# Zero products ahead of the first operands, and the last row blocks' bias, sums, squares and stores in a new order

## Chip, cores and metric

The kernel runs on the eight cores of one Trainium2 chip, each with its own slice of the tokens and without exchange between cores. The metric is the device time in microseconds of the slowest core.

## The reference

The input is 8192 tokens of width 2048. Cut to what matters:

```
q, k, v = x @ Wq.T, x @ Wk.T, x @ Wv.T            # 16 heads of 128
s = einsum('bshd,bsgd->bshg', q, k) / sqrt(128)   # among the heads of one token
x = layernorm(x + (softmax(s) @ v) @ Wo.T)
r = x @ base_w.T + base_b
gate = the two largest of softmax(x @ router_w.T), renormalised, 8 experts
x = layernorm(x + r + 2 * sum over experts of gate * (x @ A_e) @ B_e)   # rank 16
```

The second layer norm, over the 2048 columns of each token, is the last thing done; it needs the sum and the squares of a whole row.

## The kernel before

Each core has 1024 tokens. The five large products (Q, K, V, O and the base weight of the feed-forward layer, called MQ, MK, MV, MO, MF) are computed by a scheme with seven block products in place of eight (a Strassen form). Each block product is done for two column halves, so a large product has 14 phases (NPH), and a phase has four slices of the summed index. The program counter `t` runs over all 280 slices (NPAIR), and each engine walks over the same `t` with an order written out by hand.

To keep float32 precision each operand is split in two: ScalarE casts it to the rounded form (lines 690 for weights, 715 for activations), VectorE subtracts that from the original (lines 970 and 1055), and TensorE does three products per block (high x high, high x low, low x high). A slice is 24 products of 128x128 by 128x512 (line 524). Weights of slice `w` are cast when TensorE has finished slice `w - 2`, for there are two buffers; slices NPAIR-6, -5, -2 and -1 use a second pair (WX).

At the start SyncE loads the first weights and activations of slice 0 in two halves, then slices 1 to 3. ScalarE and VectorE split the first halves (lines 876 to 885, 1240 to 1249) and TensorE begins with them.

Accumulated phases are added from PSUM to the result quarters in SBUF (AC) by VectorE (`evict`, line 988). A row block `n` is 128 tokens by 2048 columns, seen as four column quarters `a` = 0 to 3. Blocks 8 to 11 are complete after phase 11 of MF; blocks 12 to 15 get their quarter 2 from phase 12 and their quarter 3 from phase 13, the last. The work for the norm of the output:

- Blocks 8 to 11: `row_sums` (line 1096, bias added to all 2048 columns with the sum accumulated), `deviations` (ScalarE, lines 789 and 793), `row_factors` (lines 1161, 1163), `scale_rows` (ScalarE, line 829), one store of 1 MB (line 408).
- Blocks 12 to 15, in three parts: `part_sums` and `part_squares(n, 0)` for quarters 0 and 1 in phases 10 and 11; `next_sums` (line 1120) and `part_squares(n, 2)` (line 806) for quarter 2; `last_sums` (line 1129) for quarter 3 straight from PSUM, `last_deviations` (ScalarE, lines 817 and 821), `last_normalise` (VectorE, line 1176, two halves). For block 15 ScalarE does the second half (`last_scale`, line 837). Stores of half a block (line 497) by SyncE, in the order of its queue.

The last phase runs block by block in TensorE: for each of the four row blocks all four slices and the low-rank product (line 602), then `last_mm` is raised. VectorE ends with, for `n` = 12 to 15, `parts_together(n)`, `last_sums(n)`, `last_normalise(n)`; ScalarE with `last_deviations` of the four and `last_scale`. The bias of quarter 3 of blocks 12 to 15 is added by one instruction (line 1319) at slice NPAIR-3.

Of the kernel before, what the change touches and what calls it, by code (L numbers as in the profile page):

```python
# [8 lines left out]
F32R = mybir.dt.float32r  # L9
# [79 lines left out]
MORE_SLOTS = (NPAIR - 6, NPAIR - 5, NPAIR - 2, NPAIR - 1)  # L89

# [3 lines left out]
def build_nc():  # L94
# [111 lines left out]
    with contextlib.ExitStack() as ctx:  # L206
# [29 lines left out]
        def xq(m, i, j, p=None):  # L236
# [14 lines left out]
              for n, o in enumerate((0, 0, 2048, 0, 0, 2048, 0, 2048))]  # L251
# [16 lines left out]
                  "next_sum", "next_sq", "last_sum", "last_dev", "last_nb", "act_nrm", "row_nb", "half_w", "half_x", "half_whi",  # L268
# [51 lines left out]
        def _(sync):  # L320
# [99 lines left out]
            for t in range(NPAIR):  # L420
# [66 lines left out]
                if m == MF and ph == 13 and s >= 1:  # L487
                    store_rows(8 + s - 1)
            store_rows(11)
            for n in range(12, 16):  # L490

                for a in (0, 2):
                    if (n, a) == (15, 2):
                        sync.wait_ge(S["act_nrm"], 5)
                    else:
                        sync.wait_ge(S["ln_nrm"], 8 + 2 * (n - 12) + a // 2 + 1)
                    sync.dma_start(out=d_out[first_token(n):first_token(n) + 128,
                                             a * 512:(a + 2) * 512].rearrange(
                        "p (a e) -> p a e", a=2), in_=rows(n)[:, a:a + 2, :]
                        ).then_inc(S[f"out{n - 8}"], 16)  # L500
            for n in range(8):
                sync.wait_ge(S[f"out{n}"], 16 if n < 4 else 32)
# [3 lines left out]
        def _(pe):  # L506
# [120 lines left out]

            for t in range(NPAIR):
# [47 lines left out]
        def _(act):  # L676
# [156 lines left out]
            def last_scale():  # L833

                act.wait_ge(S["last_nb"], 1)
                r = rows(15)[:, 2:4, :]
                act.activation(out=r, in_=r, func=AF.Identity, scale=RSTD[:, 7:8],
                               bias=PARTS[:, 19:20]).then_inc(S["act_nrm"], 1)
# [48 lines left out]
            for t in range(-1, NPAIR):  # L887
# [15 lines left out]
                for now in (False, True):  # L903
# [4 lines left out]
                    if now and SUMS_AT.get(t - 2, 0) >= 8:  # L908
                        scale_rows(SUMS_AT[t - 2])
# [19 lines left out]
                if m == MF and ph == 13 and s >= 2:  # L929
                    for n in ((12, 13), (14, 15))[s - 2]:  # L930
                        part_squares(n, 2)
            for n in range(12, 16):
                last_deviations(n)
# [11 lines left out]
        def _(dve):  # L945
# [220 lines left out]
            def last_normalise(n):  # L1166
# [7 lines left out]
                for a in ((0, 2) if n < 15 else (0,)):  # L1174
                    r = rows(n)[:, a:a + 2, :]
                    dve.tensor_scalar(r, r, LASTS[:, 12 + i:13 + i], RSTD[:, c:c + 1],
                                      op0=ALU.add, op1=ALU.mult).then_inc(S["ln_nrm"], 1)
# [59 lines left out]

            dve.memset(EPSV[:], EPS).then_inc(S["set_up"], 1)
# [12 lines left out]
            for t in range(-2, NPAIR):  # L1251
                f, s = t // 4, t % 4
                m, ph = f // NPH, f % NPH
                for w in SUMS_AHEAD.get(t, (t + 2,)):
                    weight_sum(w)
                for w in AHEAD.get(t, (t + 1,)):
                    if w == NPAIR - 1:

                        evict(f - 1, 0)
                    if w > 0:  # L1260
                        weight_low(w)
                if t == NPAIR - 4:
                    evict(f - 1, 1)
                    for n in (12, 13):
                        next_sums(n)
# [23 lines left out]
                if t in SUMS_AT:  # L1289
                    row_sums(SUMS_AT[t])  # L1290
# [22 lines left out]
                if t == NPAIR - 3:  # L1313
                    for n in (14, 15):
                        next_sums(n)

                    u4 = acc(3, 1).rearrange("p (b e) -> p b e", b=4)
                    dve.wait_ge(S["ev_dve"], evicted_dve(MF * NPH + 11))
                    dve.tensor_tensor(u4, u4, BIAS[:, 1536:2048].unsqueeze(1)
                                      .broadcast_to((128, 4, 512)), op=ALU.add)  # L1320
            for n in range(12, 16):
# [56 lines left out]
```

## Time and profile before

| | |
|---|---|
| timed runs, median (lowest to highest) | 1672.7 us (1671.8 to 1857.89) |
| profiled execution, its own time | 1673.01 us |
| its span, slowest core (core 3) | 1671.2 us |
| spans of the eight cores | 1669.0 to 1671.2 us |
| TensorE busy, products | 1646.4 us (99%) |
| TensorE busy, weight loads | 1357.2 us (81%) |
| VectorE busy | 1142.0 us (68%) |
| ScalarE busy | 643.4 us (38%) |
| DMA | 282.17 MB, mean 169 GB/s |

The profile is one execution, and its page shows the slowest core. Its own time is 1.8 us more than the span from the first to the last instruction. PE is TensorE (matmul), DVE VectorE, ACT ScalarE, SP SyncE, whose queue issues the DMAs. `L524` is line 524 of the kernel before. Matmuls are pipelined and their ends are modelled, so a busy share near 100% does not mean peak rate. Times of rows are microseconds from the start of the span of the core concerned, each core with its own zero.

### The profile page before, as it was taken

To read this page: it belongs to the slowest core of one execution; us is meant where nothing else is said; L and a number is where in the kernel's file an instruction comes from. 1 tells how busy PE (TensorE), PEld (TensorE's weight loads), DVE (VectorE), ACT (ScalarE), POOL (GpSimd) and SP (SyncE) were. 2 spreads that over 40 slices of the span, in tenths; PEclk is the share of its full clock that TensorE was granted. 3 is DMA by queue.
4 is the path that set the end of the run, shared out by engine and by line. 5 is a ranking of instruction groups with operands and counts; after the bars stand their busy time and mean duration, and the time that the engine had idled before them with its cause. 6 is when DMAs were issued, how large, how long until landed. Compare 5 with 4: busy or idle time off the path is not lost.

```text
span 1671.2 us, 23293 instructions; the slowest of 8 cores (1669.0 to 1671.2 us)
## 1 busy us (share of the span) xinstructions
PE 1646.4 (99%) x8456; PEld 1357.2 (81%) x8456; DVE 1142.0 (68%) x1194; ACT 643.4 (38%) x722; POOL 1.2 (0%) x5
## 2 busy tenths in 40 slices
PE   8999999999999999999999999999999999999996
PEld 6888888888888888888888888888888888878774
DVE  3587667557776766787686453988876538588776
ACT  3333323233332324344334545333335452323255
POOL 0000000000000000000000000000000000000000
PEclk9999999999999999999999999999999999999998
DMA  9474268746534878687347554443635324233525
GB/s 292 151 201 151 76 204 247 208 129 182 159 119 151 250 233 249 215 242 237 101 140 239 178 194 145 140 139 101 227 127 189 127 88 139 76 126 126 189 64 202
DMA packets 106704, 282.17 MB, mean 169 GB/s; under 512 B 8288, under 2 KB 41184, under 8 KB 105312
## 3 DMA queue, kind: packets, MB, share of 16 engines
q1 hardware_dynamic: 106592, 280.68, 52.7%
q8 instruction: 70, 1.15, 0.3%
q14 instruction: 42, 0.34, 0.1%
HBM read 247.09 MB, written 33.55 MB: 168 GB/s over the span
## 4 chain that ended last, share of the span: by engine, by line
PE 91%; DVE 4%; DVEq 1%; ACT 1%; issue 1%; DMA 1%; ACTq 0%; SPq 0%
PE PS L524 84%; PE PS L574 2%; PE PS L545 2%; PE PS L602 1%; DVE AC L988 1%; PE PS L558 1%; DVE SR L1055 1%; PE PS L536 1%; DMA XR<-xq 1%; ACT SR L715 1%; DMA MISC<-k_rows 1%; DVE TW L965 0%; DVE XR L1049 0%; DVE WH L970 0%; ACTq L803 0%
## 5 line engine op out<-in xcount | busy, mean ns | idle before, releaser
L524 PE MATMUL PS<-WH,SR 128*128 128x512 f32 x3936 | 917.5, 392 | 3.8 <-DVE WH L970 2.7
L524 PEld LDWEIGHTS PS<-WH,SR 128*128 128x128 f32 x3936 | 734.1, 188 | 161.9 <-issue 11.8
L524 PE MATMUL PS<-SR,WH 128*128 128x512 f32 x2688 | 613.6, 391 | 7.9 <-ACT SR L879 5.7
L524 PEld LDWEIGHTS PS<-SR,WH 128*128 128x128 f32 x2688 | 507.3, 189 | 113.9 <-issue 8.3
L690 ACT CAST WH<-TW 128x1024 fp32r<-128x1024 f32 x160 | 168.6, 1054 | 563.2 <-PE PS L524 537.6
L970 DVE TENSOR_TENSOR WH<-TW,WH 128x1024 fp32r<-128x1024 f32 x160 | 195.9, 1224 | 210.8 <-ACT WH L690 210.8
L970 DVE TENSOR_TENSOR WH<-WR,WH 128x1024 fp32r<-128x1024 f32 x115 | 140.7, 1224 | 261.6 <-ACT WH L690 261.3
L690 ACT CAST WH<-WR 128x1024 fp32r<-128x1024 f32 x115 | 121.0, 1053 | 356.3 <-PE PS L524 346.5
L1055 DVE TENSOR_TENSOR SR<-XR,SR 128x1024 fp32r<-128x1024 f32 x199 | 242.5, 1219 | 10.3 <-ACT SR L715 10.2
L715 ACT CAST SR<-XR 128x1024 fp32r<-128x1024 f32 x199 | 208.9, 1050 | 5.8 <-DMA XR<-xq 5.7
L965 DVE TENSOR_TENSOR TW<-WR,TW 128x1024 f32<-128x1024 f32 x160 | 194.9, 1218 | 6.0 <-DMA TW<-wv 3.2
L988 DVE TENSOR_TENSOR AC<-PS,AC 128x1024 f32<-128x1024 f32 x158 | 188.7, 1217 | 0.1
L545 PEld LDWEIGHTS PS<-MISC 128*128 128x128 f32 x256 | 31.0, 191 | 1.2
L574 PEld LDWEIGHTS PS<-MISC,XR 128*128 128x128 f32 x256 | 30.8, 190 | 0.6
L764 ACT COPY MISC<-AC 32x256 f32<-32x256 f32 x60 | 24.2, 404 | 17.9 <-PE PS L545 17.2
L545 PE MATMUL PS<-MISC 128*128 128x128 f32 x256 | 31.1, 275 | 0.0
L574 PE MATMUL PS<-MISC,XR 128*128 128x136 f32 x256 | 30.9, 279 | 0.0
L1040 DVE TENSOR_TENSOR XR<-XR 128x1024 f32<-128x1024 f32 x20 | 24.4, 1218 | 0.0
L1034 DVE TENSOR_TENSOR XR<-XR 128x1024 f32<-128x1024 f32 x20 | 24.4, 1218 | 0.0
L1044 DVE TENSOR_TENSOR XR<-XR 128x1024 f32<-128x1024 f32 x20 | 24.3, 1217 | 0.0
L1049 DVE TENSOR_TENSOR XR<-XR 128x1024 f32<-128x1024 f32 x20 | 24.3, 1216 | 0.0
L524 PE MATMUL PS<-WX,SR 128*128 128x512 f32 x96 | 22.6, 389 | 0.0
(112 smaller groups left out, 407.2 us busy)
## 6 DMA issues: line engine op xcount, KB each, us to landing
WR<-wk SPq DMA_DIRECT2D x56, 512.0 KB, 5.4
WR<-wv SPq DMA_DIRECT2D x56, 512.0 KB, 6.7
WR<-wo SPq DMA_DIRECT2D x56, 512.0 KB, 4.4
WR<-bw SPq DMA_DIRECT2D x56, 512.0 KB, 3.6
WR<-wq SPq DMA_DIRECT2D x55, 512.0 KB, 6.0
XR<-xq SPq DMA_DIRECT2D x39, 512.0 KB, 9.7
TW<-wq SPq DMA_DIRECT2D x16, 512.0 KB, 5.1
q_rows<-AC SPq DMA_DIRECT2D x8, 1024.0 KB, 6.7
```

The costliest lines, as they stand in the source:

```text
L524: inst = pe.matmul(out, stat, mov, start=(first and c == 0 and n == 0), stop=(last and c == 1 and n == 2))
L545: inst = pe.matmul(PS[:, bk * 512 + u * 128:bk * 512 + (u + 1) * 128], VT[b % 2][:, u * 128:(u + 1) * 128], BD[:, u * 128:(u + 1) * 128], ...
L574: inst = pe.matmul(bank(bk)[:, 0:136], XR[:, o:o + 128], LARW[:, kc * 136:(kc + 1) * 136], start=(kc == 0), stop=(kc == 15))
L690: act.copy(out=wslot(w, 0).bitcast(F32R), in_=w_source(w)).then_inc(S["w_hi"], 1)
L715: act.copy(out=slot(x, 0).bitcast(F32R), in_=s_source(x)).then_inc(S["s_hi"], 1)
L965: inst = dve.tensor_tensor(tsum(w), ring(w), tsum(w), op=ALU.subtract)
L970: dve.tensor_sub(wslot(w, 1).bitcast(F32R), w_source(w), wslot(w, 0).bitcast(F32R)).then_inc(S["w_lo"], 1)
L988: return dve.tensor_tensor(a, ps, b, op=ALU.add)
L1034: inst = dve.tensor_tensor(xq(m, 1, 0, p), xq(m, 1, 0, p), xq(m, 1, 1, p), op=ALU.add)
L1040: inst = dve.tensor_tensor(xq(m, 0, 0, p), xq(m, 1, 0, p), xq(m, 0, 0, p), op=ALU.subtract)
L1044: inst = dve.tensor_tensor(xq(m, 0, 1, p), xq(m, 0, 1, p), xq(m, 0, 0, p), op=ALU.subtract)
L1055: dve.tensor_sub(slot(x, 1).bitcast(F32R), s_source(x), slot(x, 0).bitcast(F32R)).then_inc(S["s_lo"], 1)
```

## The change

- VectorE first clears half a weight buffer (`zeros`); TensorE multiplies it with itself 22 times (NWARM) into banks 4 to 7 before its first real product, then raises `warm`. VectorE waits for `warm` before it writes that buffer in the split of slice 1.
- The bias of quarter 3 of blocks 12 to 15 is added in phase 11, slice 1. Since phase 11's eviction then carries it on to blocks 8 to 11, the bias of that quarter is cleared afterwards.
- `row_sums(11)` comes before the last two weight splits, `next_sums` of all four blocks right after the last evictions, `part_squares(n, 2)` of all four at slice NPAIR-3.
- `scale_rows(10)` and `(11)` come behind `last_deviations(12)` and `(13)` on ScalarE, and the stores of blocks 10 and 11 behind those of blocks 12 and 13 on SyncE.
- Block 15 is normalised and stored in four quarters: two by VectorE with stores from SyncE, two by ScalarE with stores from ScalarE.

The diff, without the hunk that adds `last_nrm`, `zeros` and `warm` to the list of semaphores:

```
@@ -88,6 +88,10 @@
 MORE_SLOTS = (NPAIR - 6, NPAIR - 5, NPAIR - 2, NPAIR - 1)
+NWARM = 22
+
+ROW_SCALES = {NPAIR - 5: 8, NPAIR - 4: 9}
+
 LATE_STORE = {(MV, 0): 2, (MV, 3): 3, (MV, 4): 3, (MV, 13): 2}
@@ -484,22 +488,20 @@
                     sync.wait_ge(S["s_lo"], s_group(MF, P6, 1) + 4)
                     sync.dma_start(out=LB_L1, in_=d_lb[:, 1024:2048]).then_inc(S["lb1_ld"], 16)
                     sync.dma_start(out=BIAS, in_=d_bb[:]).then_inc(S["bias_ld"], 16)
-                if m == MF and ph == 13 and s >= 1:
+                if m == MF and ph == 13 and s in (1, 2):
                     store_rows(8 + s - 1)
-            store_rows(11)
-            for n in range(12, 16):
-
-                for a in (0, 2):
-                    if (n, a) == (15, 2):
-                        sync.wait_ge(S["act_nrm"], 5)
-                    else:
-                        sync.wait_ge(S["ln_nrm"], 8 + 2 * (n - 12) + a // 2 + 1)
-                    sync.dma_start(out=d_out[first_token(n):first_token(n) + 128,
-                                             a * 512:(a + 2) * 512].rearrange(
-                        "p (a e) -> p a e", a=2), in_=rows(n)[:, a:a + 2, :]
-                        ).then_inc(S[f"out{n - 8}"], 16)
+            for k, (n, a, w) in enumerate([(12, 0, 2), (12, 2, 2), (13, 0, 2), (13, 2, 2),
+                                           (14, 0, 2), (14, 2, 2), (15, 0, 1), (15, 1, 1)]):
+
+                if (n, a) in ((13, 0), (14, 0)):
+                    store_rows(10 if n == 13 else 11)
+                sync.wait_ge(S["ln_nrm"], 9 + k)
+                sync.dma_start(out=d_out[first_token(n):first_token(n) + 128,
+                                         a * 512:(a + w) * 512].rearrange(
+                    "p (a e) -> p a e", a=w), in_=rows(n)[:, a:a + w, :]
+                    ).then_inc(S[f"out{n - 8}"], 16)
             for n in range(8):
-                sync.wait_ge(S[f"out{n}"], 16 if n < 4 else 32)
+                sync.wait_ge(S[f"out{n}"], 16 if n < 4 else 32 if n < 7 else 64)
         @block.tensor
@@ -625,6 +627,12 @@
                     {"score": scores, "av": attend, "lt": to_features, "lra": low_rank_in,
                      "gt": mid_transposed}[kind](n, at)
+
+            pe.wait_ge(S["zeros"], 1)
+            z = wslot(1, 1)[:, 0:512].bitcast(F32R)
+            for k in range(NWARM):
+                inst = pe.matmul(bank(4 + k % 4), z[:, 0:128], z, start=True, stop=True)
+            inst.then_inc(S["warm"], 1)
             for t in range(NPAIR):
                 f, s = t // 4, t % 4
                 m, ph = f // NPH, f % NPH
@@ -833,9 +841,15 @@
             def last_scale():
                 act.wait_ge(S["last_nb"], 1)
-                r = rows(15)[:, 2:4, :]
-                act.activation(out=r, in_=r, func=AF.Identity, scale=RSTD[:, 7:8],
-                               bias=PARTS[:, 19:20]).then_inc(S["act_nrm"], 1)
+                for a in (2, 3):
+                    r = rows(15)[:, a, :]
+                    act.activation(out=r, in_=r, func=AF.Identity, scale=RSTD[:, 7:8],
+                                   bias=PARTS[:, 19:20]).then_inc(S["last_nrm"], 1)
+                for a in (2, 3):
+                    act.wait_ge(S["last_nrm"], a - 1)
+                    act.dma_start(out=d_out[first_token(15):first_token(15) + 128,
+                                            a * 512:(a + 1) * 512], in_=rows(15)[:, a, :]
+                                  ).then_inc(S["out7"], 16)
             def take_features(k, bk):
                 n, j = LT_OF[k]
@@ -905,8 +919,8 @@
                         exponential(SM_AT[t - 1])
                     if now and t - 1 in SUMS_AT:
                         deviations(SUMS_AT[t - 1])
-                    if now and SUMS_AT.get(t - 2, 0) >= 8:
-                        scale_rows(SUMS_AT[t - 2])
+                    if now and t in ROW_SCALES:
+                        scale_rows(ROW_SCALES[t])
                     for u, bk, kind, n in BESIDE.get((m, ph), ()):
                         if (u + 2) // 4 == s and (u // 4 == s) == now:
                             {"score": take_scores, "av": take_attended, "lt": take_features,
@@ -926,11 +940,15 @@
                     gate_exponential(0 if ph == 1 else 1)
                 if m == MF and (ph, s) in ((10, 2), (10, 3), (11, 2), (11, 3)):
                     part_squares(10 + s + 2 * (ph - 10), 0)
-                if m == MF and ph == 13 and s >= 2:
-                    for n in ((12, 13), (14, 15))[s - 2]:
+                if t == NPAIR - 3:
+                    for n in range(12, 16):
                         part_squares(n, 2)
-            for n in range(12, 16):
-                last_deviations(n)
+            last_deviations(12)
+            scale_rows(10)
+            last_deviations(13)
+            scale_rows(11)
+            last_deviations(14)
+            last_deviations(15)
             last_scale()
@@ -1171,8 +1189,8 @@
                 if n == 15:
                     dve.tensor_tensor(PARTS[:, 19:20], LASTS[:, 15:16], RSTD[:, 7:8],
                                       op=ALU.mult).then_inc(S["last_nb"], 1)
-                for a in ((0, 2) if n < 15 else (0,)):
-                    r = rows(n)[:, a:a + 2, :]
+                for a in ((0, 2) if n < 15 else (0, 1)):
+                    r = rows(n)[:, a:a + (2 if n < 15 else 1), :]
                     dve.tensor_scalar(r, r, LASTS[:, 12 + i:13 + i], RSTD[:, c:c + 1],
                                       op0=ALU.add, op1=ALU.mult).then_inc(S["ln_nrm"], 1)
@@ -1235,6 +1253,7 @@
                 dve.tensor_tensor(mid, mid, l2.unsqueeze(3).broadcast_to((128, 4, 8, 16)),
                                   op=ALU.mult).then_inc(S["g_mid"], 1)
+            dve.memset(wslot(1, 1)[:, 0:512], 0.0).then_inc(S["zeros"], 1)
             dve.memset(EPSV[:], EPS).then_inc(S["set_up"], 1)
             dve.wait_ge(S["half_whi"], 1)
             dve.tensor_sub(wslot(0, 1)[:, 0:512].bitcast(F32R), ring(0)[:, 0:512],
@@ -1253,15 +1272,20 @@
                 m, ph = f // NPH, f % NPH
                 for w in SUMS_AHEAD.get(t, (t + 2,)):
                     weight_sum(w)
+                if t == NPAIR - 4:
+                    row_sums(11)
                 for w in AHEAD.get(t, (t + 1,)):
                     if w == NPAIR - 1:
                         evict(f - 1, 0)
+                    if w == 1:
+
+                        dve.wait_ge(S["warm"], 1)
                     if w > 0:
                         weight_low(w)
                 if t == NPAIR - 4:
                     evict(f - 1, 1)
-                    for n in (12, 13):
+                    for n in range(12, 16):
                         next_sums(n)
@@ -1286,7 +1310,7 @@
                     softmax_in(SM_AT[t])
                 if t - 1 in SM_AT:
                     softmax_out(SM_AT[t - 1])
-                if t in SUMS_AT:
+                if t in SUMS_AT and SUMS_AT[t] != 11:
                     row_sums(SUMS_AT[t])
                 if t - 1 in SUMS_AT:
                     n = SUMS_AT[t - 1]
@@ -1310,14 +1334,13 @@
                                       op=ALU.subtract).then_inc(S["lb_diff"], 1)
                 if m == MF and (ph, s) in ((10, 2), (10, 3), (11, 2), (11, 3)):
                     part_sums(10 + s + 2 * (ph - 10))
-                if t == NPAIR - 3:
-                    for n in (14, 15):
-                        next_sums(n)
+                if m == MF and (ph, s) == (11, 1):
                     u4 = acc(3, 1).rearrange("p (b e) -> p b e", b=4)
-                    dve.wait_ge(S["ev_dve"], evicted_dve(MF * NPH + 11))
                     dve.tensor_tensor(u4, u4, BIAS[:, 1536:2048].unsqueeze(1)
                                       .broadcast_to((128, 4, 512)), op=ALU.add)
+                    dve.drain()
+                    dve.memset(BIAS[:, 1536:2048], 0.0)
             for n in range(12, 16):
                 parts_together(n)
                 last_sums(n)
```

## Rows read from the trace of the kernel before

**Rows 1.** The view of all cores: span and mean granted clock of TensorE.
```profile
core 0: 1670.7 us, clock 0.997
...
core 3: 1671.2 us, clock 0.996
...
core 6: 1670.0 us, clock 0.997
```
**Rows 2.** Core 3, start, order of time: start us, us, engine, operation, count, [idle, releaser].
```profile
15.81 54.48 PE L524 MATMUL PS<-SR,WH 128*128 128x512 f32 x232 [2.16 <-DVE WH L970]
```
**Rows 3.** Core 3, one stretch: length, TensorE busy (matmuls), granted clock, DMA share, GB/s.
```profile
17.10:20.60 3.50, 3.50 (x10) 0.52 0.90 292
```
**Rows 4.** Core 0, the same view of the first products.
```profile
9.01:14.50 5.49, 5.49 (x13) 1.00 1.05 323
```
**Rows 5.** Core 0, VectorE at the start, order of time.
```profile
14.72 1.22 DVE L970 TENSOR_TENSOR WH<-WR,WH 128x1024 fp32r<-128x1024 f32 x1
...
24.08 1.23 DVE L970 TENSOR_TENSOR WH<-WR,WH 128x1024 fp32r<-128x1024 f32 x1 [2.61 <-ACT WH L690]
```
**Rows 6.** Core 3, VectorE at the start, order of time.
```profile
14.34 1.22 DVE L970 TENSOR_TENSOR WH<-WR,WH 128x1024 fp32r<-128x1024 f32 x1
...
24.40 1.22 DVE L970 TENSOR_TENSOR WH<-WR,WH 128x1024 fp32r<-128x1024 f32 x1 [3.30 <-ACT WH L690]
```
**Rows 7.** Core 6, TensorE and VectorE at the start, order of time.
```profile
15.90 8.44 PE L524 MATMUL PS<-SR,WH 128*128 128x512 f32 x36 [2.28 <-DVE WH L970]
...
22.86 1.23 DVE L970 TENSOR_TENSOR WH<-WR,WH 128x1024 fp32r<-128x1024 f32 x1 [1.97 <-ACT WH L690]
```
**Rows 8.** Core 3, TensorE in the last stage, order of time.
```profile
1636.38 2.90 PE L524 MATMUL PS<-WX,SR 128*128 128x512 f32 x12
...
1655.42 2.88 PE L524 MATMUL PS<-WX,SR 128*128 128x512 f32 x12
```
**Rows 9.** Core 3, VectorE in the last stages, order of time.
```profile
1594.63 1.23 DVE L970 TENSOR_TENSOR WH<-TW,WH 128x1024 fp32r<-128x1024 f32 x1 [1.55 <-ACT WH L690]
...
1631.65 1.23 DVE L970 TENSOR_TENSOR WX<-WR,WX 128x1024 fp32r<-128x1024 f32 x1 [0.64 <-ACT WX L690]
...
1634.16 1.22 DVE L970 TENSOR_TENSOR WX<-WR,WX 128x1024 fp32r<-128x1024 f32 x1
...
1637.85 2.29 DVE L1096 SCALAR_TENSOR_TENSOR AC<-AC,XR 128x2048 f32<-128x2048 f32 x1
...
1644.61 2.29 DVE L1319 TENSOR_TENSOR AC<-AC,XR 128x2048 f32<-128x2048 f32 x1
...
1648.53 0.69 DVE L1129 SCALAR_TENSOR_TENSOR AC<-PS,AC 128x512 f32<-128x512 f32 x1
...
1658.96 0.69 DVE L1129 SCALAR_TENSOR_TENSOR AC<-PS,AC 128x512 f32<-128x512 f32 x1
...
1663.42 0.69 DVE L1129 SCALAR_TENSOR_TENSOR AC<-PS,AC 128x512 f32<-128x512 f32 x1
...
1665.90 0.81 DVE L1176 TENSOR_SCALAR AC<-AC,LASTS,RSTD 128x1024 f32<-128x1024 f32 x1
```
**Rows 10.** Core 3, ScalarE in the last stages, order of time.
```profile
1636.32 2.09 ACT L829 ACTIVATE AC<-AC,NEGMU,RSTD 128x2048 f32<-128x2048 f32 x1
...
1642.84 4.08 ACT L829 ACTIVATE AC<-AC,NEGMU,RSTD 128x2048 f32<-128x2048 f32 x2
1647.00 0.72 ACT L806 ACTIVATE XR<-AC,PARTS 128x512 f32<-128x512 f32 x1
...
1650.59 0.72 ACT L817 ACTIVATE XR<-AC,PARTS 128x512 f32<-128x512 f32 x1
...
1666.08 1.24 ACT L837 ACTIVATE AC<-AC,PARTS,RSTD 128x1024 f32<-128x1024 f32 x1 [0.59 <-DVE PARTS L1172]
```
**Rows 11.** Core 3, two stretches of stores: busy of engines, clock, DMA share, GB/s.
```profile
1646.20:1651.90 5.70, 5.70 (x25) 4.36 (x24) 2.45 (x10) 4.89 (x12) 0.00 (x0) 1.00 0.99 367
1667.40:1670.50 3.10, 0.00 (x0) 0.00 (x0) 0.00 (x0) 0.00 (x0) 0.00 (x0) 0.50 0.90 336
```

More of the change, by code:

```diff
@@ L267, in build_nc @@
                   "lb_diff", "bias_ld", "last_mm", "part_sum", "part_sq",
-                  "next_sum", "next_sq", "last_sum", "last_dev", "last_nb", "act_nrm", "row_nb", "half_w", "half_x", "half_whi",
+                  "next_sum", "next_sq", "last_sum", "last_dev", "last_nb", "act_nrm", "row_nb", "last_nrm", "zeros", "warm", "half_w", "half_x", "half_whi",
                   "half_xhi", "half_wlo", "half_xlo"]
```

## Prediction

> **What bounds the kernel now.** I read the view of all cores first. The slowest core sets the metric: core 3 with 1671.2 us, then core 0 with 1670.7 and core 6 with 1670.0 [rows 1]. The profiled execution took 1673.0 us, so 1.8 us lie outside its span; the three timed runs have a median of 1672.7, 0.3 less. My sum runs against 1673.0. A run of this kernel tells 2% (33 us) from no change; all that follows is a few tenths of a per cent.
>
> Next, the timeline in order of time at the two ends. In between TensorE goes from product to product, and what remains is the time before it is fully fed and the time after its last product. A check that the middle adds nothing of its own: the second operand split of slice 3 (VectorE, L970, waiting for TensorE to finish slice 1) starts at 24.08, 24.40 and 22.86 on cores 0, 3 and 6 [rows 5 to 7], and span minus that is 1646.6, 1646.8 and 1647.1 us. Whatever a core loses before slice 3 it keeps to the end.
>
> The start. First products come in at half rate: 13 in 5.49 us on core 0, 0.42 us each [rows 4], against (2.90 - 0.17) / 12 = 0.23 in the last stage [rows 8]. The granted clock printed beside them is 1.00 all the same; I believe the spacing: that is 1.2 GHz, not 2.4. Slice 1 then starts when its operands are ready and slice 0 is through. On core 3 the split ends at 14.34 + 1.22 = 15.56 and the products start at 15.81, 0.25 later, after 2.16 us of idle [rows 2, 6]; then the granted clock falls to 0.52 for 3.5 us [rows 3]. On core 6 they start at 15.90, the clock stays, and slice 3's split comes 22.86 - 15.90 = 6.96 later [rows 7]. So core 3 should have been at 15.81 + 6.96 = 22.77 and was at 24.40: the fall cost 1.63 us. Core 0's operands were ready at 14.72 + 1.22 = 15.94, which allows 15.94 + 0.25 + 6.96 = 23.15; it was at 24.08. It lost 0.93 because slice 0, begun late and at half rate, was not through.
>
> The end. TensorE's last product ends at 1655.42 + 2.88 = 1658.30 [rows 8], but the last block's sum (L1129, which needs only that product and its turn) starts at 1663.42 [rows 9]. 5.1 us lie between. The wait is for the turn: blocks 12 to 15 go round between VectorE and ScalarE in 1663.42 - 1658.96 = 4.46 us each [rows 9], and the first of them starts only at 1648.53, when VectorE has added the bias of the last quarter (L1319, 2.29 us at 1644.61) and ScalarE the scaling of blocks 10 and 11 (4.08 us at 1642.84) and the squares (from 1647.00) [rows 9, 10].
>
> **The change part by part.**
>
> **Products of zeros.** VectorE clears 128x512 ahead of everything; no row clears so much, so 0.06 us (the one-element clear of this kernel) is one end and the 0.69 of a two-operand 128x512 pass [rows 9] the other; I take the upper. TensorE can begin at about 1.8. Twenty-two products: if the clock rises after 3.5 us (8 at half rate), they end at 1.8 + 3.5 + 14 x 0.23 = 8.5; if after 5.5 us as on core 0 (13 at half rate) [rows 4], at 1.8 + 5.5 + 9 x 0.23 = 9.4. Slice 0's 24 real products then take 24 x 0.23 = 5.5 and end between 14.0 and 14.9 where their operands allow, ahead of slice 1's earliest start on cores 0, 3 and 6 (16.19, 15.81, 15.90). The delay of the first real product on cores whose data comes early thus costs nothing; its cover is the wait for slice 1's operands. VectorE's new wait for the last zero product stands ahead of the split of slice 1 at 14.34 [rows 6], long after 9.4, so nothing queues behind it. Core 0 gains its 0.93 (1669.8), core 3 its 1.63 (1669.6) if its clock stays, core 6 nothing: it is now the slowest, 1670.0. Gain in the metric: 1.2 us.
>
> The Trainium skill (TensorE: Matmul & The Clock Gate, "What's actually happening") has half rate as the default, released by activity, and reports that the number of products at half rate differs between runs of one kernel. By it the burst could end a microsecond earlier or later, and a repeat may find core 3's fall on another core or on none.
>
> **Bias of the last quarter.** L1319 leaves the last stage (-2.29 us of VectorE) and goes into phase 11, slice 1, with a wait for its own writes and a clear of 512 columns (0.06 to 0.69). There it pushes the split at 1594.63 by 2.29 + 0.69 - 1.55 (idle ahead of it [rows 9]) = 1.4 us, so that it ends at 1597.3. Its cast had been released as TensorE began the slice before, 1.2 us ahead of the split, and a slice takes 24 x 0.23 = 5.5: TensorE wants it at 1594.63 - 1.2 + 5.5 = 1598.9. The cover is 1.6 us; gone, its excess would cost once. The wait on an earlier eviction goes with it and was free.
>
> **Row sums of block 11, sooner.** The 2.29 us pass at 1637.85 and its small followers (2.5 in all) move ahead of the last two weight splits, of which the first had idled 0.64 [rows 9]. The second ended at 1634.16 + 1.22 = 1635.38 and now ends at 1635.38 + 2.5 - 0.64 = 1637.2. TensorE wants it after six products of the slice before: 1636.38 + 6 x 0.23 = 1637.76 [rows 8]. Free by 0.5 us; past that every microsecond is TensorE's.
>
> **Sums and squares sooner.** All four next sums run together; VectorE is through by 1637.2 + 1.2 (an eviction half) + 4 x 0.62 = 1640.9. ScalarE ends the scaling of block 9 at 1638.41 and no longer idles for block 11's sum, whose deviations took 2.4 (sum out at 1637.85 + 2.5, scaling from 1642.84): 1640.8; four squares, 1650.59 - 1647.00 = 3.59 [rows 10], so 1644.4. L1129 of block 12 needs only the first of these and is done by then, so block 12's last squares come at 1644.4 instead of 1650.59. L1129 of block 13 (1658.96 - 4.46 = 1654.50) followed them by 3.9, so it comes at 1648.3, and block 15's turn at 1648.3 + 2 x 4.46 = 1657.2. That is before 1658.30. The last block now waits for TensorE, and its sum starts at about 1658.4 instead of 1663.42: 5.0 us. Scaling of blocks 10 and 11, 2.04 each, sits in ScalarE's gaps: from about 1646.0 and 1650.3, while its next squares (0.8 after their L1129) are due at 1649.1 and 1653.6. Their stores move behind those of blocks 12 and 13 on SyncE's queue; nobody but the end waits for them.
>
> **Last block in quarters.** Before, the halves end at 1666.71 and 1667.32 [rows 9, 10] and data flow from 1667.4 to 1670.5, 0.7 us before the end [rows 11]. The first quarter is ready after about 0.45 instead of 0.81 (bounds 0.40 and 0.69), so the same megabyte starts 0.4 us earlier. ScalarE issues two of the stores; this trace has no store from there. Its last quarter is computed some 4.0 us after L1129, at 1662.4, and the flow reaches its bytes near 1664.3: 1.9 us of cover for the issue. Gain 0.4 (bounds 0.1 and 0.4).
>
> The Trainium skill (DMA: Bandwidth & Descriptors, "Anatomy of one DMA — SWDGE (gpsimd) path") puts about 2 us fixed on a transfer, most of it the receipt from HBM, plus bytes at 436 GB/s. By it the last quarter would land 1662.4 + 2.6 = 1665.0, and the tail would save 1.2 instead of 0.4, an estimate from that page. The row speaks against it: the megabyte itself takes 3.1 us [rows 11].
>
> One thing is closer than it looks. From block 12 on, six megabytes (blocks 12, 10, 13, 11, 14, 15) are stored without a pause. Block 12's first half can flow from 1647.8; at the 367 GB/s of two such stores [rows 11] a megabyte takes 2.86, so the sixth ends at 1665.0. The chain gives 1658.4 (L1129) + 2.5 (to L1176) + 0.45 (quarter) + 0.7 (to the first data) + 3.0 (the megabyte) = 1665.05. Both plus 0.7: 1665.8. The queue equals the chain.
>
> Sum: 1671.2 - 5.0 - 0.4 = 1665.8; minus 1.2 from the start = 1664.6; plus 1.8 = 1666.4 us.
>
> **The rivals.**
> 1. The clock falls in the gap. The zeros fill TensorE early, but slice 0 now ends near 14.5 and up to 1.7 us of idle stand ahead of slice 1, also on core 0, which had none. Core 3's fall followed 2.16 us of idle; core 6 idled 2.28 and kept its clock [rows 2, 7]. A fall costs 1.63; on core 0 it gives 1669.8 + 1.63 = 1671.4, no gain at the start: 1667.8. By the page on the clock gate (Trainium skill, same section) idling brings the half rate back; the trace agrees on core 3.
> 2. The change doesn't do what it says: zeros don't raise the clock. Then 22 x 0.42 = 9.2 us end at 11.0, slice 0 takes 12 products at half rate and 12 at full to 18.8, every core passes slice 3's split at 18.8 + 6.96 = 25.8, 1.4 later than core 3 did: 1673.0 - 5.4 + 1.4 = 1669.0. For it: nothing in the trace shows what the chip counts as work.
> 3. The round between VectorE and ScalarE stays the bound: a slip of over 1.1 us somewhere before block 13 (a square waiting for a next sum, TensorE waiting 1 us for the moved row sum) puts L1129 1 to 3 us later: 1667.4 to 1669.4. The estimate chains six steps, so this is real.
> 4. The other side: the six stores. They end the kernel, and before they were spread with pauses. With the start's gain they flow from 1646.6 and must end by 1670.5 to be no slower: 3.98 us a megabyte, 264 GB/s. Against 367 that is far, but all eight cores write at once and the start, with loads, showed 292 [rows 3]. At 250 GB/s the sixth ends at 1671.8: 1674.3 us, slower by 0.1%.
>
> **How the numbers follow.** Forecast 50%, between 1665.6 and 1667.3; rival 1 22%; rival 2 5%; rival 3 15%; rival 4 3%; 5% for better, down to 1665.0, by the page's quarters or a luckier start. Range 1665.0 to 1669.4; what it leaves out is rival 4 and the worst of rival 3. No case comes near 33 us: faster by over 2% 0.005, within 2% 0.985, slower 0.01.
>
> **What would show it.** Right: products of zeros from about 1.8 to 8.5 to 9.5; slice 0's at 0.23 apart; slice 3's split at 22.0 to 23.2 on all cores; no idle on TensorE after slice 1 and none at the last two splits; L1129 of block 15 within 0.2 of TensorE's end, with VectorE waiting for it; the end 7.4 after that; stores without pause from 1647. Wrong: a granted clock of 0.5 after slice 1 starts; L1129 following L1176 without idle; stores flowing on after both halves of block 15 are long issued; an idle of TensorE near 1637.

## The result and the profile after

The changed kernel took 1669.45 us (median of 18 runs, 1668.27 as the lowest), the kernel before 1672.96 beside it: ratio 0.9982, 95% interval 0.9975 to 0.9989. The gain is 3.0 to 3.5 us where 6.6 had been forecast, and the time lies just outside the range, 0.05 us above its upper end. Some executions of any version come out 20 us and more longer; all times from here on are medians without them (1669.44 for the changed kernel, 1672.70 for the kernel before). Each later group of runs had the kernel before beside it again, at 1672.64, 1672.64 and 1672.87, so times are compared across the groups.

The view of all cores of the changed kernel, against [rows 1]:

```profile
core 0: 1667.2 us, clock 0.998
core 1: 1665.8 us, clock 0.998
...
core 5: 1669.2 us, clock 0.997
core 6: 1668.5 us, clock 0.997
```

The slowest core is another one, and the cores lie 3.4 us apart (1665.8 to 1669.2) where they lay 2.2 apart. To part start and tail I use the check of the prediction on every core: span minus the start of slice 3's operand split. Whatever is lost ahead of that split is the start's; the remainder is the rest of the kernel with its tail.

| kernel (its profile) | latest split of slice 3, of eight cores | remainder, lowest to highest of the cores | end minus start of block 15's sum |
|---|---|---|---|
| before | 24.40 | 1646.6 to 1647.1 | 7.8 to 8.3 |
| changed | 25.18 | 1643.4 to 1645.9 | 9.5 to 12.2 |

Before, the remainder is the same on every core; now it differs by 2.5 us. The mean of the eight fell from 1646.8 to 1644.5. The tail gave 2.3 us, not 5.4.

**The start.** The changed kernel's TensorE on core 5 (start us, us, engine, line, operation, count, idle ahead and its releaser): the products of zeros, slice 0, slices from 1 on; below it VectorE's split of slice 3.

```profile
1.87 7.45 PE L634 MATMUL PS<-WH 128*128 128x512 f32 x22 [1.87 <-DVE WH L1256]
9.16 5.60 PE L526 MATMUL PS<-SR,WH 128*128 128x512 f32 x24
16.61 7.78 PE L526 MATMUL PS<-SR,WH 128*128 128x512 f32 x26 [1.85 <-DVE WH L988]
```
```profile
25.18 1.23 DVE L988 TENSOR_TENSOR WH<-WR,WH 128x1024 fp32r<-128x1024 f32 x1 [3.71 <-ACT WH L698]
```

The 22 zero products take 7.45 us and end at 9.3, and slice 0's 24 take 5.60, 0.23 apart: zeros do bring the full clock. Then 1.85 us of idle stand ahead of slice 1, and the split of slice 3 comes 25.18 - 16.61 = 8.57 later instead of 6.96. The granted clock fell to 0.53 for 3.5 us, as it had on core 3 [rows 3, 6], and that cost 1.6 us (length, busy time of the engines, granted clock, share of the DMA engines, GB/s):

```profile
16.60:20.10 3.50, 3.49 (x9) 2.72 (x10) 2.36 (x2) 2.10 (x3) 0.00 (x0) 0.53 0.89 267
```

Core 0, with 1.67 us of idle, shows what the start gives without a fall:

```profile
9.47 5.72 PE L526 MATMUL PS<-SR,WH 128*128 128x512 f32 x24 [0.17 <-ACT SR L893]
16.86 7.31 PE L526 MATMUL PS<-SR,WH 128*128 128x512 f32 x31 [1.67 <-DVE WH L988]
```
```profile
23.83 1.23 DVE L988 TENSOR_TENSOR WH<-WR,WH 128x1024 fp32r<-128x1024 f32 x1 [1.97 <-ACT WH L698]
```

23.83 - 16.86 = 6.97: the clock stayed. Its split of slice 3 was late only because slice 1's data came late.

**The tail.** Core 3, VectorE, then TensorE, then ScalarE, to be laid beside [rows 8 to 10]:

```profile
1628.93 2.29 DVE L1114 SCALAR_TENSOR_TENSOR AC<-AC,XR 128x2048 f32<-128x2048 f32 x1
...
1633.68 1.21 DVE L988 TENSOR_TENSOR WX<-WR,WX 128x1024 fp32r<-128x1024 f32 x1
...
1656.26 0.69 DVE L1147 SCALAR_TENSOR_TENSOR AC<-PS,AC 128x512 f32<-128x512 f32 x1 [1.58 <-PE PS L526]
...
1658.74 0.99 DVE L1194 TENSOR_SCALAR AC<-AC,LASTS,RSTD 128x512 f32<-128x512 f32 x2
```
```profile
1634.22 2.90 PE L526 MATMUL PS<-WX,SR 128*128 128x512 f32 x12
...
1653.27 2.88 PE L526 MATMUL PS<-WX,SR 128*128 128x512 f32 x12
```
```profile
1638.68 0.72 ACT L814 ACTIVATE XR<-AC,PARTS 128x512 f32<-128x512 f32 x1
...
1642.28 0.73 ACT L825 ACTIVATE XR<-AC,PARTS 128x512 f32<-128x512 f32 x1
...
1643.42 2.08 ACT L837 ACTIVATE AC<-AC,NEGMU,RSTD 128x2048 f32<-128x2048 f32 x1
```

Every step of the moved chain is there. The row sum of block 11 stands ahead of the last splits; the second of them ends at 1633.68 + 1.21 = 1634.89, while TensorE wants it after six products of its slice, at 1634.22 + 1.37 = 1635.59: 0.7 us free, forecast 0.5. The squares start at 1638.68 and block 12's last ones at 1642.28, 3.6 later as forecast, and the scaling of block 10 sits behind them. TensorE ends at 1653.27 + 2.88 = 1656.15, and block 15's sum starts at 1656.26, with 1.58 us of idle that TensorE's product ended. Against slice 3's split, that sum came 1639.0 us after it on core 3 before (1663.42 - 24.40) and comes 1633.7 after it now (1656.26 - 22.56): 5.3 us gained, 5.0 forecast. The bias in its new place, on the same core:

```profile
1590.45 2.28 DVE L1340 TENSOR_TENSOR AC<-AC,XR 128x2048 f32<-128x2048 f32 x1
1592.94 0.48 DVE L1343 MEMSET XR<- 128x512 f32 x1 [0.21 <-issue]
...
1593.68 1.22 DVE L988 TENSOR_TENSOR WH<-TW,WH 128x1024 fp32r<-128x1024 f32 x1
```

Its 2.28 us, and 0.48 for clearing 512 columns, push the split behind them to 1593.68, and it ends at 1594.90. By the prediction's way of reckoning TensorE wants it one slice after the cast was released: the casts ahead of it start at 1585.88 and 1591.32, so a slice is 5.44, and 1591.32 + 5.44 = 1596.76, or 1.9 us later. No idle of TensorE appears there.

So the sum of the last block starts as early as forecast, and the kernel still ends late. Core 6, block 15's sum and then four microseconds at a time:

```profile
1656.33 0.69 DVE L1147 SCALAR_TENSOR_TENSOR AC<-PS,AC 128x512 f32<-128x512 f32 x1 [1.58 <-PE PS L526]
```
```profile
1644.00:1648.00 4.00, 4.00 (x17) 2.94 (x17) 3.11 (x11) 2.65 (x5) 0.00 (x0) 1.00 0.63 165
1648.00:1652.00 4.00, 4.00 (x18) 2.97 (x17) 3.31 (x12) 2.77 (x4) 0.00 (x0) 1.00 1.08 272
1652.00:1656.00 4.00, 4.00 (x19) 3.14 (x17) 2.04 (x7) 0.38 (x2) 0.00 (x0) 1.00 1.06 349
1656.00:1660.00 4.00, 0.22 (x1) 0.00 (x0) 2.60 (x10) 2.12 (x5) 0.00 (x0) 0.92 1.07 325
1660.00:1664.00 4.00, 0.00 (x0) 0.00 (x0) 0.00 (x0) 0.51 (x1) 0.00 (x0) 0.50 1.07 242
1664.00:1668.00 4.00, 0.00 (x0) 0.00 (x0) 0.00 (x0) 0.00 (x0) 0.00 (x0) 0.50 0.76 227
```

The kernel before on the same core, two of its stretches:

```profile
1656.00:1660.00 4.00, 0.74 (x4) 0.28 (x2) 2.90 (x13) 1.11 (x3) 0.00 (x0) 0.93 0.75 258
1660.00:1664.00 4.00, 0.00 (x0) 0.00 (x0) 2.99 (x11) 1.11 (x3) 0.00 (x0) 0.50 0.66 213
```

Look at the last two columns. Before, the share of 0.66 to 0.75 means pauses between the stores. Now, from 1648 to 1664, the DMA engines are never free, and they move 272, 349, 325 and 242 GB/s, 297 in the mean, against 367 in [rows 11]. Core 6 has the lowest rate of the eight; the others move 307 to 332 over these 16 us. Block 15's sum starts at 1656.33, its quarters are ready 3.5 to 4.2 us later, and data flow on until well after 1664. The end comes 12.2 us after that sum (10.7 in the mean of the cores); on the kernel before it was 7.8 to 8.3.

### The profile page after: what moved, and what is told of

Same layout as the page of the kernel before. It is cut to its first block, busy times and chain, and to the rows that moved or that the text cites. A ratio compares the mean times of both kernels' runs of the same rounds, so it can differ in the third digit from the quotient of the medians.

```text
span 1669.2 us, 23347 instructions; the slowest of 8 cores (1665.8 to 1669.2 us)
## 1 busy us (share of the span) xinstructions
PE 1651.5 (99%) x8478; PEld 1361.0 (82%) x8478; DVE 1142.1 (68%) x1197; ACT 643.5 (39%) x723; POOL 1.2 (0%) x5
## 4 chain that ended last, share of the span: by engine, by line
PE 92%; DVE 3%; DMA 1%; DVEq 1%; issue 1%; ACT 1%; SPq 0%; ACTq 0%
PE PS L526 85%; PE PS L576 2%; PE PS L547 2%; PE PS L604 2%; DVE AC L1006 1%; PE PS L560 1%; DVE SR L1073 1%; PE PS L538 1%; DMA XR<-xq 1%; ACT SR L723 1%; DVE TW L983 0%; DVE XR L1067 0%; DMA MISC<-v_rows 0%; DVE WH L988 0%; DMA v_rows<-AC 0%
```

## The experiments

Theory A: the six megabytes of stores that now follow each other are the bound of the tail. B: the quarters, or the stores that ScalarE issues, land late of themselves. C: the gain was lost at the start. For each run the table has its time and the same three numbers as above, which are those of its one profiled execution.

| kernel | time, us | latest split | remainder | end minus sum |
|---|---|---|---|---|
| changed, no stores of 10 and 11 | 1666.39 | 23.31 | 1641.2 to 1641.9 | 7.5 to 8.3 |
| changed, no store of 11 | 1666.54 | 23.69 | 1641.2 to 1641.5 | 7.5 to 7.9 |
| before, no stores of 10 and 11 | 1672.25 | 23.83 | 1646.5 to 1647.6 | 7.8 to 8.5 |
| changed, halves | 1669.51 | 23.51 | 1643.4 to 1644.9 | 9.7 to 11.1 |
| changed, block 10 early | 1669.14 | 23.23 | 1642.5 to 1645.2 | 7.7 to 10.4 |
| block 10 on VectorE | 1666.50 | 22.89 | 1641.4 to 1642.2 | 7.7 to 8.5 |
| the same, halves | 1666.59 | 23.36 | 1641.4 to 1641.9 | 7.8 to 8.1 |
| the same, no zeros | 1667.6, 1669.1 | 24.81 | 1641.1 to 1641.9 | 7.6 to 8.2 |
| changed, no zeros | 1670.58 | 24.52 | 1642.9 to 1645.0 | 9.1 to 11.3 |
| before, zeros only | 1672.26 | 23.03 (six cores) | 1646.8 to 1647.1 (six cores) | 7.8 to 8.1 (six cores) |
| changed, 26 zeros | 1670.05 | 23.90 | 1643.0 to 1646.0 | 9.4 to 12.4 |

**Without the stores of blocks 10 and 11.** 2 MB of the output are left out, and the last wait of SyncE leaves out these two stores as well; that line of each edit that drops stores isn't shown.

```
-                if (n, a) in ((13, 0), (14, 0)):
-                    store_rows(10 if n == 13 else 11)
```

> The changed kernel without the two stores of blocks 10 and 11 (2 MB of output left out). Theory A, the stores are the bound of the new tail: from block 12 on six megabytes share one stream of stores, and the end waits for its last byte, not for the last sum. Then with four megabytes the pauses come back, block 15's data flow as soon as they are issued, the end comes 7.2 to 7.8 us after the start of block 15's sum (L1147's line) instead of 9.4 to 12.2, and the time falls by 2 to 3.5 us below the changed kernel, to 1666.0 to 1667.5. Theory B, the quarters or the stores issued by ScalarE land late of themselves: the end stays 9.4 us or more after that sum, time 1669.4. Theory C, the lost gain is at the start (the granted clock falls ahead of slice 1): tail as in the changed kernel, time 1669.4.

1666.39 us, ratio to before 0.9964 (0.9950 to 0.9977): 3.1 us below the changed kernel, and by chance the forecast's own number. Core 6 (its span, block 15's sum, the stretches as above):

```profile
core 6: 1664.7 us, clock 0.999
```
```profile
1656.69 0.69 DVE L1145 SCALAR_TENSOR_TENSOR AC<-PS,AC 128x512 f32<-128x512 f32 x1 [1.59 <-PE PS L524]
```
```profile
1648.00:1652.00 4.00, 4.00 (x19) 3.13 (x18) 3.03 (x11) 2.67 (x3) 0.00 (x0) 1.00 0.68 241
1652.00:1656.00 4.00, 4.00 (x19) 3.10 (x18) 2.31 (x9) 0.74 (x3) 0.00 (x0) 1.00 0.58 217
1656.00:1660.00 4.00, 0.59 (x3) 0.16 (x1) 2.42 (x10) 1.75 (x4) 0.00 (x0) 1.00 0.55 169
1660.00:1664.00 4.00, 0.00 (x0) 0.00 (x0) 0.18 (x1) 0.87 (x2) 0.00 (x0) 0.59 0.78 262
```

The share falls to 0.55 to 0.78: the pauses are back. The end comes 1664.7 - 1656.69 = 8.0 after the sum. The quarters and ScalarE's stores are all still there, so B is out. The gain stands in the remainder, which fell from 1643.4 to 1645.9 to 1641.2 to 1641.9 and holds nothing of the start, so C cannot be the 3 us.

**The same cut in the kernel before.** Also 2 MB of output left out.

```
-            store_rows(11)
-                if m == MF and ph == 13 and s >= 1:
+                if m == MF and ph == 13 and s in (1, 2):
```

> The kernel before without the stores of blocks 10 and 11 (2 MB of output left out): the counterpart of the same cut in the changed kernel, which gave 3 us. Theory A: before, the stores had pauses and the round of VectorE and ScalarE was the bound, so this gives nothing: within 0.4 us of before, 1672.5 to 1673.2. Rival (2 MB less of stores are worth 3 us in any order, by less traffic beside the last stage): 1669.7 to 1671.

1672.25 against 1672.64, ratio 0.9998 (0.9985 to 1.0011): no change that can be told. The same stores cost 3 us after. The change made a bound of them.

**Without the store of block 11 alone.** 1 MB of output left out.

```
-                if (n, a) in ((13, 0), (14, 0)):
-                    store_rows(10 if n == 13 else 11)
+                if (n, a) == (13, 0):
+                    store_rows(10)
```

> The changed kernel without the store of block 11 alone (1 MB of output left out). Theory A, a backlog of stores of 3 us on average at 3.1 to 3.6 us a megabyte: one megabyte less empties it, so most of the 3 us of the cut of two come from the first, 1666.4 to 1667.2. Rival (each megabyte costs its share, as if all traffic slowed the end): half of 3 us, 1667.9.

1666.54 us, and a remainder of 1641.2 to 1641.5 on every core, all that the cut of two gave. It is a backlog that one megabyte less empties, not a price for each megabyte.

**Block 15 in halves.**

```
-    (14, 0, 2), (14, 2, 2), (15, 0, 1), (15, 1, 1)]):
+    (14, 0, 2), (14, 2, 2), (15, 0, 2), (15, 2, 2)]):
-                for a in (2, 3):
-                    r = rows(15)[:, a, :]
...
+                r = rows(15)[:, 2:4, :]
```

> The changed kernel with block 15 in two halves as before: VectorE the first, ScalarE the second, both stored from SyncE. Theory A (the stream of six megabytes is the bound): the halves are ready 0.4 to 0.6 us later than the quarters but the stream still holds blocks 11 and 14 then, so the time is that of the changed kernel within 0.5 us, 1669.0 to 1669.9. Theory B (late landing of the quarters): 1 us or more faster than the changed kernel. The prediction's own term would make it 0.4 slower.

1669.51 (0.9980, 0.9968 to 0.9992), remainder 1643.4 to 1644.9: not told apart from the changed kernel. The quarters neither help nor hurt while the stream is full.

**Block 10 early on ScalarE.**

```
-ROW_SCALES = {NPAIR - 5: 8, NPAIR - 4: 9}
+ROW_SCALES = {NPAIR - 5: 8, NPAIR - 4: 9, NPAIR - 3: 10}
             last_deviations(12)
-            scale_rows(10)
-            last_deviations(13)
             scale_rows(11)
+            last_deviations(13)
```

with their stores one place earlier on SyncE.

> The changed kernel with the scaling of block 10 put ahead of the squares of blocks 12 to 15 on ScalarE, that of block 11 behind block 12's squares, and their stores ahead of block 12's and 13's. Theory A: block 10's megabyte flows some 3.5 us sooner, into the pause ahead of block 12, while blocks 12 to 15 start 2.0 us later, of which VectorE's wait for TensorE (1.6 us) takes most: block 15's sum starts 0.5 us later. The stream from its start holds six megabytes, but starts about 3.4 us before block 12's did: it is empty earlier by 1 to 3 us, and the time falls to 1667.0 to 1668.5. Theories B and C: 0 to 0.5 us slower than the changed kernel, 1669.4 to 1669.9.

A miss: 1669.14 (0.9979, 0.9968 to 0.9989), 0.3 us below the changed kernel where 1 to 2.5 had been expected. Block 15's sum on core 6:

```profile
1657.59 0.69 DVE L1146 SCALAR_TENSOR_TENSOR AC<-PS,AC 128x512 f32<-128x512 f32 x1
```

No idle ahead of it: VectorE's turn, not TensorE, is last again. It starts 1634.9 us after that core's split of slice 3, 1.1 later than in the changed kernel (0.5 had been expected), and the stores still run on. In the mean of the eight cores the end comes 9.4 us after that sum instead of 10.7. What the stream gained at its head, 1.3 us, the chain gave back but for 0.2.

**Block 10 on VectorE.** After block 12's sum VectorE waits 1.8 us for ScalarE's squares of that block. It now scales block 10 itself just before that sum; the sum starts 0.8 us later and the wait shrinks by as much. ScalarE scales block 11 in block 10's place; stores in the order 8, 9, 10, 12, 11, 13, 14, 15.

```
-                    else:
+                    elif n == 10:
+                        dve.wait_ge(S["ln_std"], 11)
+                        dve.reciprocal(RSTD[:, 2:3], STD[:, 2:3])
+                        dve.drain()
+                        dve.tensor_scalar(rows(10), rows(10), NEGMU[:, 2:3], RSTD[:, 2:3],
+                                          op0=ALU.add, op1=ALU.mult).then_inc(S["row_nb"], 1)
+                    else:
                         row_factors(n)
```

> The changed kernel with block 10 scaled by VectorE right after the next sums, where VectorE idles 1.8 us for block 12's squares, and block 11 scaled by ScalarE in block 10's old place; their stores ahead of block 12's and 13's. Theory A (the stream of six stores bounds the tail): block 10's megabyte flows 3.9 us sooner, block 15's sum stays where it is, within 0.3 us, so the stream starts about 3.9 us sooner and is dry when block 15's quarters come, or nearly: 1 to 2.5 us faster than the changed kernel, 1667.0 to 1668.4. Rival A2 (what bounds is the rate that eight cores can store at, and more stores at once lower it, as the run with block 10 early suggested): less than 0.7 us faster, 1668.8 to 1669.4.

1666.50 us, ratio to before 0.9965 (0.9950 to 0.9979), lower than expected and the best kernel here that stores its whole output, 2.9 us below the changed one. Core 6 (span; the scaling of block 10 and block 15's sum on VectorE; the stretches):

```profile
core 6: 1664.2 us, clock 0.999
```
```profile
1638.85 1.35 DVE L1325 TENSOR_SCALAR AC<-AC,NEGMU,RSTD 128x2048 f32<-128x2048 f32 x1
...
1656.24 0.69 DVE L1149 SCALAR_TENSOR_TENSOR AC<-PS,AC 128x512 f32<-128x512 f32 x1 [1.55 <-PE PS L529]
```
```profile
1644.00:1648.00 4.00, 4.00 (x17) 2.98 (x16) 3.04 (x11) 2.62 (x4) 0.00 (x0) 1.00 0.66 222
1648.00:1652.00 4.00, 4.00 (x17) 2.97 (x17) 3.35 (x12) 0.80 (x2) 0.00 (x0) 1.00 1.08 330
1652.00:1656.00 4.00, 4.00 (x19) 3.05 (x17) 1.99 (x6) 0.32 (x2) 0.00 (x0) 1.00 1.05 330
1656.00:1660.00 4.00, 0.13 (x1) 0.00 (x0) 2.60 (x10) 2.21 (x5) 0.00 (x0) 1.00 0.76 193
1660.00:1664.00 4.00, 0.00 (x0) 0.00 (x0) 0.00 (x0) 0.43 (x1) 0.00 (x0) 0.57 0.75 262
```

The scaling takes 1.35 us and costs block 15's sum nothing: 1.55 us of idle still stand ahead of it. The rate while the stream is full is no higher, 330 GB/s at a share of 1.05 to 1.08. But the share falls to 0.76 before block 15 is due. The store stream started sooner, and the end comes 1664.2 - 1656.24 = 8.0 after the sum. Rival A2, that the rate alone decides and a sooner start gives nothing, is out; A stands.

**The same with halves.** The edit of the halves on top.

> The kernel with block 10 scaled by VectorE and block 15 back in two halves, both stored from SyncE. There the stream is dry when block 15 comes, so its quarters should be worth the prediction's own term: 0.4 us slower than with quarters (1667.2 against 1666.8). If the quarters are worth nothing even here: within 0.2.

1666.59 us (1666.4 to 1666.9 over four runs) against 1666.50, end minus sum 7.8 to 8.1 against 7.7 to 8.5. Even with the stream dry, the quarters' 0.4 us don't show.

**The same without zeros.** The edit of the next experiment on top.

> The kernel with block 10 scaled by VectorE, without the products of zeros. The start's term added to a tail that TensorE bounds: 0.4 (as on the kernel before) to 1.2 us (as on the changed kernel) slower, 1667.2 to 1668.0; on cores whose third split is late, slice 0's products not through when slice 1's operands are ready.

1667.6 and 1669.1 us in two runs, slower than 1666.50 as expected; two runs give no size. The profile is plainer. VectorE on core 4, the splits of slices 1 and 3:

```profile
14.96 1.22 DVE L985 TENSOR_TENSOR WH<-WR,WH 128x1024 fp32r<-128x1024 f32 x1
...
24.81 1.23 DVE L985 TENSOR_TENSOR WH<-WR,WH 128x1024 fp32r<-128x1024 f32 x1 [2.95 <-ACT WH L696]
```

The operands are ready at 14.96 + 1.22 = 16.18, which would allow 23.39; the split comes at 24.81. TensorE went from slice 0 into slice 1 without idle: slice 0 was not through, as on core 0 before [rows 5].

**The changed kernel without zeros.** The clear and the wait of VectorE that belong to them go too.

```
-            pe.wait_ge(S["zeros"], 1)
-            z = wslot(1, 1)[:, 0:512].bitcast(F32R)
-            for k in range(NWARM):
-                inst = pe.matmul(bank(4 + k % 4), z[:, 0:128], z, start=True, stop=True)
-            inst.then_inc(S["warm"], 1)
```

> The changed kernel without the products of zeros and without the clear and the wait that belong to them; all of the tail's changes stay. The prediction's term: 1.2 us slower than the changed kernel, 1670.6, with slice 0's first 9 to 13 products 0.42 us apart. Rival (the burst only moves the loss, since slice 0 now ends with idle ahead of slice 1 and the clock falls on some core): the same as the changed kernel within 0.5 us, 1669.4. Either way the tail is unchanged: the end 9.4 to 12.2 us after block 15's sum starts.

1670.58 (0.9989, 0.9977 to 1.0000), 1.1 us more than the changed kernel. The remainder is that of the changed kernel within the scatter of single profiles: 1643.7 in the mean of the cores, against 1644.5 there and 1643.9 in the run with halves.

**Zeros alone on the kernel before.** The same lines added to it.

> The kernel before with the 22 products of zeros alone (clear, products, wait), nothing of the tail changed. If the start and the tail add up, as theory A has it: 1.2 us faster than before, 1671.8 where before has 1672.9 (the kernel with all but the zeros was 1.2 slower than the changed one). Rival: the start's gain exists only because the tail's backlog starts sooner with it, then 0 to 0.3.

1672.26 against 1672.64: 0.4 us of the 1.2 expected. The interval of the ratio, 0.9980 to 1.0046, holds both no change and what was expected (0.9993). Its row in the table holds six cores, without 4 and 5.

**26 zeros.** `NWARM = 26`.

> The changed kernel with 26 products of zeros in place of 22. Four more put slice 0 0.9 us later, so that less idle stands ahead of slice 1 (1.67 and 1.85 us on the two latest cores of the changed kernel's profile). If falls of the granted clock on the core with the longest idle set the metric: 0.3 to 0.8 us faster, 1668.6 to 1669.1. If not: within 0.3 us of the changed kernel, 1669.4, and no core's third split later than slice 1's start plus 6.96.

A miss: 1670.05 (0.9985, 0.9973 to 0.9996), 0.6 above the changed kernel where 0.3 to 0.8 below or no change had been expected; by the ratios the two are not told apart. On core 0 slice 3's split came 0.69 us later than its operands allowed: slice 0 was delayed too far. That core's span was also the longest, 1669.0, but with a remainder of 1646.0; most of its lateness is the tail's. Nothing more follows from this run.

Taken over all profiles, the start is clear. Without zeros (four profiles, 32 cores) slice 3's split is over 0.2 us later than slice 1's operands allow on 16 cores, and the latest split of a profile is 24.4 in the mean (23.83 to 24.81). With 22 zeros (eight profiles, 64 cores) it is so on one, the fall on core 5, and the latest is 23.5 in the mean (22.89 to 25.18). The zeros are worth some 0.9 us by these profiles, each a single execution, and 0.4 and 1.1 by the two timed pairs of more than two runs.

## Why the prediction was wrong

| step | forecast | measured |
|---|---|---|
| block 15's sum waits for TensorE | 5.0 us sooner | 5.3 sooner, idle ahead of it 1.58 |
| moved bias, moved row sum | hidden, 1.6 and 0.5 us to spare | hidden, 1.9 and 0.7 |
| zeros | 1.2 | 0.9 over the profiles, 0.4 and 1.1 in time |
| quarters | 0.4 | nothing, with the stream full or dry |
| six stores in a stream | ends with the chain, 0 | 3 us of bound |

The step that failed is "at the 367 GB/s of two such stores [rows 11] a megabyte takes 2.86, so the sixth ends at 1665.0 ... The queue equals the chain". The mechanism was seen; its term was mis-sized. In the stream of the changed kernel the cores moved 297 to 332 GB/s, 3.2 to 3.5 us a megabyte. Over six megabytes that is 2 to 4 us more than at 2.86, and the missing time is 3. The rate came from one stretch of 5.7 us on one core, in which two whole blocks were stored in 1 MB each; four of the six megabytes of the stream are stored in halves and quarters of a block. And two chains of equal length stood side by side without a charge for it: with no slack between them, any error of the rate could only lengthen the end. The cut of 2 MB (-3.1 us after, -0.4 before), of 1 MB (-2.9) and block 10 on VectorE (-2.9) show that this is the whole of the missing tail. The prediction had named the sign: data flow on core 6 until well past 1666, and block 15's last store was issued by 1661.

Rival 4 had this mechanism and gave it 3%, but only as a way to be slower than before. Its milder half, slower than 367 but faster than 264 GB/s, had no chance of its own. By rival 4's own reckoning (1646.6 plus six megabytes plus 2.5) the range's end of 1669.4 is reached at 3.38 us a megabyte, 310 GB/s, which lies in the middle of what the cores did. Rival 1, a fall of the clock in the gap, happened on one core of the profile, after 1.85 us of idle, at the forecast price (1.6 us), and is rare: one core in 64. Rival 2 is refuted by slice 0's products 0.23 us apart right behind the zeros. Rival 3 did not occur. With each time counted from slice 3's split, the chained steps held to 0.6 us, all on the early side: the squares and block 15's sum by 0.3, block 13's sum by 0.6.

The page of the Trainium skill on DMA (DMA: Bandwidth & Descriptors, "Anatomy of one DMA — SWDGE (gpsimd) path") would have made the quarters worth 1.2 us, the prediction's estimate from that page's fit for GpSimd's transfers. In the kernels whose stream is dry, halves and quarters end alike, so no run here shows it.

What stays open is why the rate falls. Shares of 1.05 to 1.1 with 240 to 350 GB/s say that each packet takes longer. That eight cores store at once does not explain it alone: in the kernel before, between 1647 and 1648 of its own zero, every core moves 362 to 397 GB/s with blocks 10 and 11. Nor does the lack of pauses: with block 12's and later stores, single microseconds of 236 to 272 GB/s at a share of 1.1 occur on core 5 of the kernel before, and of 270 on core 7 of the run without the two stores, where pauses follow that absorb them. In both, the slow stretches fall on stores of half a block or less. Whether their width matters, or which cores store in the same moment, was not tried.

## What to carry to other kernels

When a change brings stores closer together, add up the bytes from the first of them to the end and compare with the chain at the lowest rate that any core shows, not at the best stretch of the slowest one. Two chains that come out equal are a loss, not a tie. Then look for an engine that idles in the right place: moving one scaling of 1.35 us to VectorE gave back nearly all that the backlog took. The experiments show that the backlog bounded the tail; the two rules here are drawn from this one case.

## What the runs showed of the hardware

- Products of zeros bring TensorE to its full clock: 22 of them took 6.6 to 8.1 us on the 64 cores of eight profiles, and the next 24 products came 0.23 us apart on every one.
- Behind them the granted clock fell after an idle of 1.85 us on one core (to 0.53 for 3.5 us, 1.6 us lost); on another, 2.09 us of idle cost nothing.
- In the stream of stores of the changed kernel a core moved 297 to 332 GB/s over 16 us, with single microseconds down to 178, where whole blocks of 1 MB had flowed at 358 to 397 in the kernel before.
- Clearing 128x512 on VectorE takes 0.48 us, scaling 128x2048 there 1.35, on ScalarE 2.09.
- The two stores that ScalarE issues took 0.34 and 0.38 us on its queue; SyncE's of halves and quarters took 0.34 to 1.39, with a median of 0.39.
